# Graph attention with residual and layer norm: y of the first half ahead of the weight product

## The chip, the cores and the metric

The kernel runs on the 8 cores of one Trainium2 chip. Each core computes its own 16 of the 128 graphs; nothing is exchanged between cores. The metric is the device time of the slowest core, in microseconds, for one execution; the number shown is the median of 3 runs.

## What is computed

```python
# per graph: h [64, 384], adj [64, 64] of 0/1; dep_emb is the table row of type 1 where adj is 1
hi_t = einsum('bid,de->bie', h, W1_w[:HID])[:, :, None, :] + einsum('bijd,de->bije', dep_emb, W1_w[HID:]) + W1_b
hj_t = einsum('bjd,de->bje', h, W2_w[:HID])[:, None, :, :] + einsum('bijd,de->bije', dep_emb, W2_w[HID:]) + W2_b
relevance = sum(hi_t * hj_t, axis=-1)
A = softmax(where(adj, relevance, -1e9), axis=2)
h_syn = relu(einsum('bij,bjd->bid', A, h) @ gcn_w + gcn_b)
out = layernorm(x + h_syn @ Wo_w + Wo_b)
```

## The kernel before, in words

A core holds 1024 rows (16 graphs of 64 nodes) as two halves g = 0 and 1 of 512 rows; a half is 4 tiles of 128 rows (two graphs each), and the hidden size of 384 is 3 chunks of 128 (KC). Names:

- **m** is the product of the two weight matrices W1 and W2 (L783 to L801), so that relevance is x m x^T plus terms of one row, one column and a constant. A 385th column of m (`row_col`) carries the row term.
- **z** (z_by_rows, L803, and z_chunk, L819) is m applied to x^T of a half, in PSUM `col_ps` (3 banks, 512 columns each). ScalarE adds the column term `w2c1` on the way to `z_sb` (z_part, L399).
- **y** (y_tile, L827) is x times gcn_w, in PSUM `row_ps` (4 banks, one for each tile). gcn_hi and gcn_lo carry `row_col` as a 385th column, and a 386th of zeros, so column 384 of y is the row term, which VectorE picks out of `y_sb` (row_part, L579).
- **rel** (rel_part, L843) is the relevance, 24 small fp32 matmuls into `att_ps`; softmax runs on VectorE and ScalarE (soft_part, exp_part, attn_part); the first half's attention is transposed by VectorE (first_transpose), the second's by TensorE (transpose_part).
- **h** (h_part, L863) is the transposed attention times y; ReLU (relu_part) and a split (h_split); **out** (out_tile, out_by_chunk) is h times Wo; then residual, statistics, norm and store.

Each large product is in three passes: each operand is split into a high part (ScalarE or VectorE copy to fp32r) and a low part (difference, on VectorE or POOL), and hi*hi, hi*lo and lo*hi are added in PSUM (product, L763). So each weight or x chunk that lands passes through a `_hi` and then a `_lo` instruction before TensorE may use it all.

The order of the work on each engine is the order in which it is written; engines meet at semaphores. The transfers are all issued by SyncE, in the order of L277 to L293. PSUM has 8 banks: `att_ps` one, `col_ps` three, `row_ps` four; `m_ps` is a view of three banks of `row_ps`. TensorE in the order before: warm-up matmuls, the small matmul c1_row (L778), m, z(0), y(0) with the constant term (L913) behind its first tile, types_to_row (L919), rel(0), z(1), one tile of y(1), h(0), three tiles of y(1), rel(1), three tiles of out(0), the transposes, the last tile of out(0), h(1), out(1).

Of the kernel before, what the change touches and what calls it, by code (L numbers as in the profile page):

```python
# [16 lines left out]
WARM_UPS = (5, 1)  # L17


def adj_resnorm_kernel(  # L20
# [37 lines left out]
    with ctx:  # L58
# [260 lines left out]
        def _(pool):  # L319
# [13 lines left out]
            for k in range(KC):  # L333
                pool.wait_ge(gcn_hi_ready, k + 1)
                nc.gpsimd.tensor_tensor(gcn_lo[:, k, 0:HID], gcn_sb[:, k, :], gcn_hi[:, k, 0:HID].bitcast(F32),  # L335
                                        ALU.subtract).then_inc(gcn_lo_ready, 1)
# [37 lines left out]
        def _(act):  # L374
# [24 lines left out]
            def z_part(g):  # L399
                for c in range(KC):  # L400

                    act.wait_ge(z_done, KC * g + c + 1)
                    nc.scalar.activation(z_sb[:, c, :], col_ps[:, c, :], ACT.Identity,  # L403
                                         bias=w2c1[:, c:c + 1]).then_inc(z_ready, 1)

            def y_tile(g, t):
                act.wait_ge(y_done, TILES * g + t + 1)
                nc.scalar.activation(y_sb[g][:, t, :], row_ps[:, t, 0:YW], ACT.Identity).then_inc(y_ready, 1)  # L408
# [72 lines left out]
        def _(dve):  # L481
# [14 lines left out]
            for e in range(KC):  # L496
                dve.wait_ge(w2_in[e], 16)
                nc.vector.tensor_copy(w2T_hi[:, e, :], w2T_sb[:, e, :]).then_inc(w2_hi_ready, 1)  # L498
                if e == 0:
                    for c in range(KC):  # L500
                        o = slice(c * P, (c + 1) * P)
                        dve.wait_ge(w1_hi_ready, c + 1)
                        nc.vector.tensor_tensor(w1T_lo[:, 0, o], w1T_sb[:, 0, o], w1T_hi[:, 0, o].bitcast(F32),
                                                ALU.subtract).then_inc(w1_lo_ready, 1)
                else:
                    dve.wait_ge(w1_hi_ready, KC + e)
                    nc.vector.tensor_tensor(w1T_lo[:, e, :], w1T_sb[:, e, :], w1T_hi[:, e, :].bitcast(F32),
                                            ALU.subtract).then_inc(w1_lo_ready, 1)

            for c in range(KC):  # L510
                dve.wait_ge(x_hi_ready, c + 1)
                nc.vector.tensor_tensor(xT_lo[0][:, c, :], xT_sb[0][:, c, :], xT_hi[0][:, c, :].bitcast(F32),
                                        ALU.subtract).then_inc(x_lo_ready[0], 1)
# [570 lines left out]
```

## Time and profile before

| | us |
|---|---|
| median of 3 runs (72.56 to 72.63) | 72.62 |
| the profiled execution | 72.74 |
| its span, slowest core (core 6) | 70.6 |
| spans of the eight cores | 69.5 to 70.6 |
| TensorE matmul busy, core 6 | 59.9 (85%) |
| VectorE, ScalarE, POOL busy, core 6 | 41.7, 30.4, 30.5 |
| chain that ended last, share of TensorE | 71% |

The profiled execution took 2.1 us more than the span of its slowest core; that lies around the instructions. "PE" is TensorE's matmuls, "PEld" its weight loads, "DVE" VectorE, "ACT" ScalarE, "SP" SyncE. Matmuls overlap in the pipeline, so the distance from one start to the next is the cost of one, not the duration of its record. One fp32 matmul shows as two records.

### The profile page before, as it was taken

The numbers are of one execution on the slowest core, as the hardware profiler recorded it, in microseconds if no ns is written. First come the engines' busy times: TensorE is split into PE (matmuls) and PEld (weight loads), VectorE is DVE, ScalarE is ACT, GpSimd is POOL, SyncE is SP. The second block draws the span as 40 slices with busy tenths as digits, with TensorE's granted clock in tenths as the row PEclk, the third lists the DMA queues.
The fourth block names the chain that finished last, engine by engine and source line by source line (L and its number), as shares of the span: only waits on it lengthen the run. The fifth ranks groups of instructions, "written<-read, shape, count | busy, mean of one in ns | idle before, by whom it ended". The sixth has DMA issues, their size and how long they took to land.

```text
span 70.6 us, 1125 instructions; the slowest of 8 cores (69.5 to 70.6 us)
## 1 busy us (share of the span) xinstructions
PE 59.9 (85%) x391; PEld 54.9 (78%) x391; DVE 41.7 (59%) x115; ACT 30.4 (43%) x65; POOL 30.5 (43%) x41
## 2 busy tenths in 40 slices
PE   4990929999999999999999999999999999992000
PEld 4940819998889999788889999989999999990000
DVE  1150445659983340283792099969898687798600
ACT  5202126379275922207433676220803279546100
POOL 5305405003999386000006999970005490075600
PEclk9999955569999999999999999999999999999855
DMA  0798999999999620000000000000000000633660
GB/s 3 188 164 224 230 326 325 319 339 331 316 392 350 261 82 7 0 5 0 0 0 0 9 0 0 0 0 0 5 0 0 9 0 0 219 125 111 225 221 13
DMA packets 4102, 8.47 MB, mean 120 GB/s; under 512 B 573, under 2 KB 2942, under 8 KB 4094
## 3 DMA queue, kind: packets, MB, share of 16 engines
q1 hardware_dynamic: 4094, 8.36, 37.4%
q8 instruction: 5, 0.08, 0.4%
q14 instruction: 3, 0.02, 0.2%
HBM read 6.79 MB, written 1.57 MB: 118 GB/s over the span
## 4 chain that ended last, share of the span: by engine, by line
PE 71%; DMA 9%; DVE 5%; SPq 3%; issue 3%; POOL 2%; ACT 1%; POOLq 0%
PE row_ps L765 12%; PE row_ps L766 12%; PE row_ps L767 11%; DMA w1T_sb<-in_w21T_dram 9%; PE col_ps L859 8%; PE att_ps L839 5%; PE col_ps L765 3%; PE col_ps L811 3%; PE col_ps L766 3%; PE col_ps L767 3%; PE col_ps L815 3%; PE col_ps L810 3%; DVE res L627 2%; POOL rstd L358 2%; PE row_ps L897 1%
## 5 line engine op out<-in xcount | busy, mean ns | idle before, releaser
L351 POOL TENSOR_TENSOR xb<-xb,wo_b_sb 128x384 f32<-128x384 f32 x8 | 9.6, 1230 | 10.1 <-DVE attnT L576 10.1
L358 POOL TENSOR_TENSOR rstd<-var_eps,minus_half 128x1 f32<-128x1 f32 x8 | 4.6, 583 | 11.6 <-DVE var_eps L642 11.6
L765 PE MATMUL row_ps<-gcn_hi,xT_hi 128*128 128x386 f32 x24 | 8.3, 346 | 0.0
L766 PE MATMUL row_ps<-gcn_lo,xT_hi 128*128 128x386 f32 x24 | 8.1, 339 | 0.0
L767 PE MATMUL row_ps<-gcn_hi,xT_lo 128*128 128x386 f32 x24 | 8.1, 338 | 0.0
L408 ACT ACTIVATE y_sb<-row_ps 128x386 f32<-128x386 f32 x8 | 4.0, 494 | 6.6 <-PE row_ps L767 6.6
L600 DVE TENSOR_TENSOR h_lo<-h_sb,h_hi 128x512 fp32r<-128x512 f32 x6 | 6.3, 1056 | 0.4 <-ACT h_hi L433 0.2
L330 POOL TENSOR_TENSOR w2T_lo<-w2T_sb,w2T_hi 128x386 fp32r<-128x386 f32 x3 | 3.0, 1009 | 6.2 <-DVE w2T_hi L498 6.2
L859 PE MATMUL col_ps<-attnT,y_sb 128*128 128x128 f32 x48 | 5.7, 275 | 0.0
L859 PEld LDWEIGHTS col_ps<-attnT,y_sb 128*128 128x128 f32 x48 | 5.6, 192 | 0.0
L429 ACT ACTIVATE h_sb<-col_ps,gcn_b_sb 128x512 f32<-128x512 f32 x6 | 4.1, 688 | 3.1 <-PE col_ps L859 3.1
L627 DVE TENSOR_TENSOR res<-row_ps,xb 128x384 f32<-128x384 f32 x8 | 4.4, 553 | 1.7 <-PE row_ps L767 0.9
L403 ACT ACTIVATE z_sb<-col_ps,w2c 128x512 f32<-128x512 f32 x6 | 3.9, 684 | 3.5 <-PE col_ps L767 2.4
L335 POOL TENSOR_TENSOR gcn_lo<-gcn_sb,gcn_hi 128x384 fp32r<-128x384 f32 x3 | 2.8, 969 | 5.4 <-ACT gcn_hi L394 5.4
L438 ACT ACTIVATE normed<-res,shift,rstd 128x384 f32<-128x384 f32 x6 | 4.0, 702 | 2.5 <-POOL shift L363 2.5
L413 ACT ACTIVATE expd<-masked,neg_max 128x64 f32<-128x64 f32 x8 | 2.7, 337 | 5.6 <-DVE neg_max L555 5.6
L765 PEld LDWEIGHTS row_ps<-gcn_hi,xT_hi 128*128 128x128 f32 x24 | 4.5, 189 | 0.1
L766 PEld LDWEIGHTS row_ps<-gcn_lo,xT_hi 128*128 128x128 f32 x24 | 4.5, 189 | 0.1
L596 DVE CAST h_hi<-h_sb 128x512 fp32r<-128x512 f32 x4 | 2.5, 627 | 3.4 <-ACT h_sb L429 3.4
L767 PEld LDWEIGHTS row_ps<-gcn_hi,xT_lo 128*128 128x128 f32 x24 | 4.5, 188 | 0.0
L632 DVE BATCH_NORM_STATS2 stats<-res 128x6 f32<-128x384 f32 x8 | 4.5, 560 | 0.0
L765 PE MATMUL row_ps<-wo_hi,h_hi 128*128 128x384 f32 x12 | 4.3, 354 | 0.0
(109 smaller groups left out, 151.9 us busy)
## 6 DMA issues: line engine op xcount, KB each, us to landing
xb<-in_xn_dram SPq DMA_DIRECT2D x2, 768.0 KB, 14.8
out_dram<-normed SPq DMA_DIRECT2D x8, 192.0 KB, 2.0
xT_sb<-in_xT_dram SPq DMA_DIRECT2D x3, 256.0 KB, 7.4
xT_sb<-in_xT_dram SPq DMA_DIRECT2D x1, 768.0 KB, 11.5
w2T_sb<-in_w21T_dram SPq DMA_DIRECT2D x3, 192.0 KB, 4.8
w1T_sb<-in_w21T_dram SPq DMA_DIRECT2D x3, 192.0 KB, 6.0
gcn_sb<-in_gcn_w_dram SPq DMA_DIRECT2D x1, 576.0 KB, 9.7
normed<-in_w2n_dram SPq DMA_DIRECT2D x1, 576.0 KB, 10.4
```

Source lines behind the costliest of these rows:

```text
L351: nc.gpsimd.tensor_tensor(xb[g][:, t, :], xb[g][:, t, :], wo_b_sb[:], ALU.add).then_inc(xb_ready, 1)
L358: nc.gpsimd.tensor_tensor(rstd[:, t:t + 1], var_eps[:, t:t + 1], minus_half[:, t:t + 1], ALU.pow).then_inc(rstd_ready, 1)
L408: nc.scalar.activation(y_sb[g][:, t, :], row_ps[:, t, 0:YW], ACT.Identity).then_inc(y_ready, 1)
L429: nc.scalar.activation(h_sb[:, c, :], col_ps[:, c, :], ACT.Relu, bias=gcn_b_sb[:, c:c + 1]).then_inc(relu_done, 1)
L438: nc.scalar.activation(normed[g][:, t, :], res[:, t, :], ACT.Identity, bias=shift[:, t:t + 1], scale=rstd[:, t:t + 1]).then_inc(norm_done, 1)
L600: nc.vector.tensor_tensor(h_lo[g][:, c, :], h_sb[:, c, :], h_hi[g][:, c, :].bitcast(F32), ALU.subtract).then_inc(h_lo_ready, 1)
L627: nc.vector.tensor_tensor(res[:, t, :], row_ps[:, t, 0:HID], xb[g][:, t, :], ALU.add).then_inc(res_ready, 1)
L632: nc.vector.bn_stats(stats[:, t, :], res[:, t, :]).then_inc(stats_ready, 1)
L765: nc.tensor.matmul(out_ap, hi_l, hi_r, start=first, stop=False)
L766: nc.tensor.matmul(out_ap, hi_l, lo_r, start=False, stop=False)
L767: return nc.tensor.matmul(out_ap, lo_l, hi_r, start=False, stop=last)
L859: mm = nc.tensor.matmul(col_ps[:, c, o], y_sb[g][:, t, c * P:(c + 1) * P], attnT[:, o], start=True, stop=True)
```

## The change

Loads: SyncE issues gcn_w in three chunks, each followed by the same chunk of x of the first half, then w2e_emb, the six weight chunks, w1e_emb, and the rest as before. TensorE runs y(0) first, chunk by chunk over the hidden size, for all four tiles (y_by_chunk), with 384 columns; then m, in `col_ps`; then c1_row; then z(0), which now goes to three banks of `row_ps` (`z_ps[0]`) and from there to `h_sb`; then 12 small matmuls (row_terms: x of a tile, stationary, times the one column `row_col`, into four columns of the free bank of `row_ps`), which take the place of column 384 of y(0). The second half's z is cut: its chunk 0 runs ahead of rel(0), its chunks 1 and 2 behind it; two tiles of y(1) run ahead of h(0) and two behind it.

```diff
-WARM_UPS = (5, 1)
+WARM_UPS = 8
...
-        z_sb = sb("z_sb", [P, KC, TOK])
+        z_last = sb("z_last", [P, KC, TOK])
         h_sb = sb("h_sb", [P, KC, TOK])
+        z_sb = (h_sb, z_last)
...
-        m_ps = row_ps[:, 0:KC, 0:YW]
+        m_ps = col_ps[:, :, 0:YW]
+        z_ps = (row_ps[:, 1:TILES, :], col_ps)
+        row_term_ps = row_ps[:, 0, 0:TILES]
...
-            sp.dma_start(w1e_emb_sb[:], w1e_emb).then_inc(w1e_emb_in, 16)
+            for k in range(KC):
+                sp.dma_start(gcn_sb[:, k, :], gcn_w[:, k, :]).then_inc(gcn_in[k], 16)
+                sp.dma_start(xT_sb[0][:, k, :], xT[0, :, k, :]).then_inc(x0_in[k], 16)
             sp.dma_start(w2e_emb_sb[:], w2e_emb).then_inc(w2e_emb_in, 16)
             for e in range(KC):
                 sp.dma_start(w2T_sb[:, e, 0:HID], w21T[:, e, 0, :]).then_inc(w2_in[e], 16)
                 sp.dma_start(w1T_sb[:, e, :], w21T[:, e, 1, :]).then_inc(w1_in[e], 16)
-            for c in range(KC):
-                sp.dma_start(xT_sb[0][:, c, :], xT[0, :, c, :]).then_inc(x0_in[c], 16)
-            sp.dma_start(gcn_sb[:], gcn_w).then_inc(gcn_in, 16)
+            sp.dma_start(w1e_emb_sb[:], w1e_emb).then_inc(w1e_emb_in, 16)
...
+            for k in range(KC):
+                act.wait_ge(gcn_in[k], 16)
+                nc.scalar.activation(gcn_hi[:, k, 0:HID], gcn_sb[:, k, :], ACT.Identity).then_inc(gcn_hi_ready, 1)
+                act.wait_ge(x0_in[k], 16)
+                nc.scalar.activation(xT_hi[0][:, k, :], xT_sb[0][:, k, :], ACT.Identity).then_inc(x_hi_ready, 1)
+            w1_part(0)
+            w1_part(1)
+            y_tile(0, 0)
+            y_tile(0, 1)
+            w1_part(2)
+            y_tile(0, 2)
+            y_tile(0, 3)
...
+            z_part(1, 0)
             exp_part(0)
-
-            z_part(1)
+            z_part(1, 1)
+            z_part(1, 2)
             y_tile(1, 0)
+            y_tile(1, 1)
             relu_part(0)
-            for t in range(1, TILES):
-                y_tile(1, t)
+            y_tile(1, 2)
+            y_tile(1, 3)
...
-                dve.wait_ge(y_ready, TILES * (g + 1))
-                nc.vector.tensor_scalar(row_term[:], y_sb[g][:, :, HID:HID + 1].rearrange("p t o -> p (t o)"),
-                                        c1c2[:, 0:1], None, ALU.add).then_inc(row_ready, 1)
+                if g == 0:
+                    dve.wait_ge(row_term_done, 1)
+                    column = row_term_ps
+                else:
+                    dve.wait_ge(y_ready, TILES * GROUPS)
+                    column = y_sb[g][:, :, HID:HID + 1].rearrange("p t o -> p (t o)")
+                nc.vector.tensor_scalar(row_term[:], column, c1c2[:, 0:1], None, ALU.add).then_inc(row_ready, 1)
...
+            y_by_chunk(0)
+
+            for e in range(KC):
+                pe.wait_ge(w2_hi_ready, e + 1)
+                pe.wait_ge(w1_lo_ready, e + 1)
                 pe.wait_ge(w2_lo_ready, e + 1)
...
+            pe.wait_ge(emb1_ready, 1)
+            nc.tensor.matmul(c1_row_ps, emb1[:], w1e_emb_sb[:, 0:HID], start=True, stop=True).then_inc(c1_row_done, 1)
...
+            def row_terms():
+
+                pe.wait_ge(row_col_ready, 1)
+                for t in range(TILES):
+                    o = slice(t * P, (t + 1) * P)
+                    for k in range(KC):
+                        mm = nc.tensor.matmul(row_term_ps[:, t:t + 1], xT_sb[0][:, k, o], row_col[:, k, :],
+                                              start=(k == 0), stop=(k == KC - 1))
+                mm.then_inc(row_term_done, 1)
...
             z_by_rows(0)
-
-            pe.wait_ge(pad_zeroed, 3)
-            pe.wait_ge(row_lo_ready, 1)
-            for t in range(TILES):
-                y_tile(0, t)
-                if t == 0:
-                    constant_term()
+            row_terms()
+            constant_term()
+
+            pe.wait_ge(m_lo_ready, KC)
+            z_chunk(1, 0)
             pe.wait_ge(c1c2_ready, 1)
             types_to_row()
             rel_part(0)
-            for c in range(KC):
-                z_chunk(1, c)
-            pe.wait_ge(y_ready, 1)
+            z_chunk(1, 1)
+            z_chunk(1, 2)
+            pe.wait_ge(pad_zeroed, 3)
+            pe.wait_ge(row_lo_ready, 1)
+            pe.wait_ge(row_ready, 1)
             y_tile(1, 0)
+            y_tile(1, 1)
             h_part(0)
-            for t in range(1, TILES):
-                y_tile(1, t)
+            y_tile(1, 2)
+            y_tile(1, 3)
```

VectorE and POOL follow: x_lo of the first half comes first on VectorE, then w2e_emb's products and the splits of the weights, then emb1; POOL forms gcn_lo ahead of w2T_lo.

The loads on SyncE, before. L280 and L281 are the weight chunks, L283 the three chunks of x of the first half, L284 gcn_w:

```order
L277 DMA w1e_emb_sb<-in_w1e_emb_dram 65x385
L278 DMA w2e_emb_sb<-in_w2e_emb_dram 128x260
L280 DMA w2T_sb<-in_w21T_dram 128x384
L281 DMA w1T_sb<-in_w21T_dram 128x384
L280 DMA w2T_sb<-in_w21T_dram 128x384
L281 DMA w1T_sb<-in_w21T_dram 128x384
L280 DMA w2T_sb<-in_w21T_dram 128x384
L281 DMA w1T_sb<-in_w21T_dram 128x384
L283 DMA xT_sb<-in_xT_dram 128x512 x3
L284 DMA gcn_sb<-in_gcn_w_dram 128x1152
```

And in the changed kernel, the same place:

```order
L283 DMA gcn_sb<-in_gcn_w_dram 128x384
L284 DMA xT_sb<-in_xT_dram 128x512
L283 DMA gcn_sb<-in_gcn_w_dram 128x384
L284 DMA xT_sb<-in_xT_dram 128x512
L283 DMA gcn_sb<-in_gcn_w_dram 128x384
L284 DMA xT_sb<-in_xT_dram 128x512
L285 DMA w2e_emb_sb<-in_w2e_emb_dram 128x260
L287 DMA w2T_sb<-in_w21T_dram 128x384
L288 DMA w1T_sb<-in_w21T_dram 128x384
L287 DMA w2T_sb<-in_w21T_dram 128x384
```

The last weight chunk (L288, third time) was the 8th transfer and is now the 13th.

TensorE behind z(0), before (L815 ends z(0), L765 to L767 are one chunk of a tile of y(0), L913 is the constant term). Nine rows of y(0) stand ahead of L913 and 27 behind it; then come L919, rel(0) (L839) and z(1):

```order
L815 MATMUL col_ps<-xT_hi0,m_lo 128x512 x3
L765 MATMUL row_ps<-gcn_hi,xT_hi0 128x386
L766 MATMUL row_ps<-gcn_lo,xT_hi0 128x386
L767 MATMUL row_ps<-gcn_hi,xT_lo0 128x386
...
L913 MATMUL att_ps<-c12,ones 128x3
...
L919 MATMUL att_ps<-ident,type_col 1x2x64
L839 MATMUL att_ps<-xT_sb0,z_sb 64x64 x24
L765 MATMUL col_ps<-xT_hi1,m_hi 128x512
```

And in the changed kernel (L849 is row_terms, L939 the constant term, L865 rel(0)):

```order
L831 MATMUL row_ps<-xT_hi0,m_lo 128x512 x3
L849 MATMUL row_ps<-row_col,xT_sb0 128x1 x12
L939 MATMUL att_ps<-c12,ones 128x3
L770 MATMUL col_ps<-xT_hi1,m_hi 128x512
L771 MATMUL col_ps<-xT_lo1,m_hi 128x512
L772 MATMUL col_ps<-xT_hi1,m_lo 128x512
...
L945 MATMUL att_ps<-ident,type_col 1x2x64
L865 MATMUL att_ps<-xT_sb0,h_sb 64x64 x24
L770 MATMUL col_ps<-xT_hi1,m_hi 128x512
```

The 36 matmuls of y(0) are gone from here, 12 small ones are new, and a third of z(1) stands ahead of rel(0).

## Rows read from the trace of the kernel before

**Rows 1.** Cores: span and mean granted TensorE clock, two of the eight.

```profile
core 3: 70.4 us, clock 0.964
...
core 6: 70.6 us, clock 0.923
```

**Rows 2.** Chain that ended last, core 6: start us, us, what.

```profile
13.23 0.32 PE row_ps L767
...
15.99 0.23 PE col_ps L810
...
22.26 0.18 PE row_ps L765
...
28.84 0.31 PE att_ps L919 x2
...
30.86 0.43 PE col_ps L765
...
38.92 2.68 PE col_ps L859 x24
...
48.08 0.37 PE row_ps L765
...
53.04 0.44 PE att_ps L853 x4
```

**Rows 3.** Windows of core 6: stretch, length, busy us per engine (x), PEclk, DMA share, GB/s.

```profile
9.00:10.00 1.00, 0.04 (x1) 0.00 (x0) 0.32 (x1) 0.52 (x1) 0.00 (x0) 0.50 1.04 332
13.00:14.00 1.00, 1.00 (x5) 1.00 (x5) 0.69 (x1) 0.02 (x1) 0.00 (x0) 0.50 0.92 293
```

**Rows 4.** Timeline of core 3, ScalarE in the opening: start, us, instruction, wait.

```profile
10.88 0.52 ACT L385 ACTIVATE w1T_hi<-w1T_sb 128x384 fp32r<-128x384 f32 x1 [1.62 <-DMA w1T_sb<-in_w21T_dram]
12.13 1.96 ACT L388 ACTIVATE xT_hi<-xT_sb 128x512 fp32r<-128x512 f32 x3 [0.73 <-DMA xT_sb<-in_xT_dram]
```

**Rows 5.** Timeline of core 3, TensorE, the first z matmul.

```profile
14.61 0.47 PE L810 MATMUL col_ps<-xT_hi,m_hi 128*128 128x512 f32 x1 [0.72 <-ACT m_hi L391]
```

**Rows 6.** Timeline of core 6, VectorE, two low parts in the opening.

```profile
9.68 0.56 DVE L507 TENSOR_TENSOR w1T_lo<-w1T_sb,w1T_hi 128x384 fp32r<-128x384 f32 x1 [1.79 <-ACT w1T_hi L385]
...
14.95 0.69 DVE L512 TENSOR_TENSOR xT_lo<-xT_sb,xT_hi 128x512 fp32r<-128x512 f32 x1 [1.21 <-ACT xT_hi L388]
```

**Rows 7.** Core 3: issue of gcn_w; then its KB and us to landing.

```profile
6.00 1.34 SPq L284 DMA_DIRECT2D gcn_sb<-in_gcn_w_dram  x1
gcn_sb<-in_gcn_w_dram SPq DMA_DIRECT2D x1, 576.0 KB, 9.1
```

**Rows 8.** The same two rows of core 5.

```profile
5.89 0.47 SPq L284 DMA_DIRECT2D gcn_sb<-in_gcn_w_dram  x1
gcn_sb<-in_gcn_w_dram SPq DMA_DIRECT2D x1, 576.0 KB, 8.4
```

**Rows 9.** Timeline of core 1, weight loads around the constant term.

```profile
21.78 0.37 PEld L913 LDWEIGHTS att_ps<-c,ones 128*128 128x128 f32 x2
22.07 0.19 PEld L765 LDWEIGHTS row_ps<-gcn_hi,xT_hi 128*128 128x128 f32 x1
22.18 0.19 PEld L766 LDWEIGHTS row_ps<-gcn_lo,xT_hi 128*128 128x128 f32 x1
```

**Rows 10.** Timeline of core 6, VectorE between the two halves.

```profile
24.02 0.16 DVE L543 TENSOR_REDUCE c1c<-att_ps 128x1 f32<-128x3 f32 x1 [2.30 <-PE att_ps L913]
...
24.76 0.68 DVE L547 TENSOR_REDUCE type_col<-adj_sb 128x1 f32<-128x512 int32 x1
...
34.93 2.64 DVE L576 STREAM_TRANSPOSE attnT<-attn 32x128 f32<-32x128 f32 x8
...
43.60 2.81 DVE L600 TENSOR_TENSOR h_lo<-h_sb,h_hi 128x512 fp32r<-128x512 f32 x2
46.92 0.37 DVE L582 TENSOR_SCALAR row_term<-y_sb,c1c 128x4 f32<-128x4 f32 x1 [0.51 <-ACT y_sb L408]
...
51.25 0.87 DVE L566 TENSOR_TENSOR attn<-expd,exp_inv 64x256 f32<-64x256 f32 x2
```

More of the change, by code:

```diff
@@ L201, in adj_resnorm_kernel @@
         y_done, y_ready = sem("y_done"), sem("y_ready")
+        row_term_done = sem("row_term_done")
         row_ready = sem("row_ready")
@@ L331, in _ @@
                                         ALU.subtract).then_inc(w2_lo_ready, 1)
[L333 to L336, printed above, removed]
             for c in range(KC):
@@ L397, in _, with z_part @@
                 nc.scalar.activation(xT_hi[1][:, c, :], xT_sb[1][:, c, :], ACT.Identity).then_inc(x_hi_ready, 1)
[L399 to L408, printed above, removed]
+            def z_part(g, c):
+                act.wait_ge(z_done, KC * g + c + 1)
+                nc.scalar.activation(z_sb[g][:, c, :], z_ps[g][:, c, :], ACT.Identity,
+                                     bias=w2c1[:, c:c + 1]).then_inc(z_ready, 1)
             def exp_part(g):
@@ L441, in _ @@
             act.wait_ge(w2c1_ready, KC)
-            z_part(0)
+            for c in range(KC):
+                z_part(0, c)
             act.wait_ge(gcn_b_in, 16)
@@ L484, in _ @@
                 nc.vector.memset(padded[:, :, HID + 1:YW], 0.0).then_inc(pad_zeroed, 1)
-            dve.wait_ge(w1e_emb_in, 16)
-            nc.vector.tensor_copy(emb1[:], w1e_emb_sb[:, HID:HID + 1].to_broadcast([DEP, P])).then_inc(emb1_ready, 1)
+            for k in range(KC):
+                dve.wait_ge(x_hi_ready, k + 1)
+                nc.vector.tensor_tensor(xT_lo[0][:, k, :], xT_sb[0][:, k, :], xT_hi[0][:, k, :].bitcast(F32),
+                                        ALU.subtract).then_inc(x_lo_ready[0], 1)
             dve.wait_ge(w2e_emb_in, 16)
@@ L498, in _ @@
                 nc.vector.tensor_copy(w2T_hi[:, e, :], w2T_sb[:, e, :]).then_inc(w2_hi_ready, 1)
[L499 to L513, printed above, removed]
+                dve.wait_ge(w1_hi_ready, e + 1)
+                nc.vector.tensor_tensor(w1T_lo[:, e, :], w1T_sb[:, e, :], w1T_hi[:, e, :].bitcast(F32),
+                                        ALU.subtract).then_inc(w1_lo_ready, 1)
+            dve.wait_ge(w1e_emb_in, 16)
+            nc.vector.tensor_copy(emb1[:], w1e_emb_sb[:, HID:HID + 1].to_broadcast([DEP, P])).then_inc(emb1_ready, 1)
             for c in range(KC):
@@ L809, in z_by_rows @@
                         o = slice(c * P, (c + 1) * P)
-                        nc.tensor.matmul(col_ps[:, c, :], m_hi[:, k, o], xT_hi[g][:, k, :], start=(k == 0), stop=False)
-                        nc.tensor.matmul(col_ps[:, c, :], m_hi[:, k, o], xT_lo[g][:, k, :], start=False, stop=False)
+                        nc.tensor.matmul(z_ps[g][:, c, :], m_hi[:, k, o], xT_hi[g][:, k, :], start=(k == 0), stop=False)
+                        nc.tensor.matmul(z_ps[g][:, c, :], m_hi[:, k, o], xT_lo[g][:, k, :], start=False, stop=False)
                     pe.wait_ge(m_lo_ready, k + 1)
@@ L814, in z_by_rows @@
                         o = slice(c * P, (c + 1) * P)
-                        mm = nc.tensor.matmul(col_ps[:, c, :], m_lo[:, k, o], xT_hi[g][:, k, :], start=False, stop=(k == KC - 1))
+                        mm = nc.tensor.matmul(z_ps[g][:, c, :], m_lo[:, k, o], xT_hi[g][:, k, :], start=False, stop=(k == KC - 1))
                         if k == KC - 1:
```

77 lines of the change are left out of this document (39 added, 38 removed).

## The prediction

> **What bounds the kernel now.** I read the spans of the cores first: they lie between 69.5 and 70.6 us, so the time is that of whichever core has the worst opening or the worst end [rows 1]. The chain of waits of core 6 comes next. From 15.99 us, where z(0) begins, TensorE is followed without a gap through z(0), y(0), rel(0), z(1), h(0) and out(0) [rows 2]. So behind the start of z(0), which I call Z, every us of TensorE's work is a us of time, unless a new wait takes its place. Ahead of Z the windows tell another story: TensorE is 0.04 us busy in the us from 9.00, while the DMA engines are full at 332 GB/s, and at 13.00 it is busy all the time at a granted clock of 0.50, which is the 1.2 GHz level [rows 3]; its matmuls of 386 columns start 0.32 us apart there [rows 2], against 0.177 later. The opening is bound by landings and partly by the clock.
>
> So the change has two sides. It takes work out of the full stretch behind Z, and it puts that work and its data ahead of m, which z(0) needs. What counts is how far Z moves.
>
> **What leaves the stretch behind Z.** From 22.26 to 28.84 lie the 36 matmuls of y(0) and the constant term [rows 2], 6.58 us. The constant term costs two weight loads, 0.22 us (next paragraph), which leaves 6.36 us, 0.177 us for each matmul. Gain 6.36 us. The rest of the reordering (z(1) chunk 0 ahead of rel(0), y(1) two and two) moves TensorE's work without adding any. The 384 columns in place of 386 are nothing here.
>
> **What comes in: the row terms.** Twelve fp32 matmuls, each with its own 128x128 of x as the stationary operand and one moving column. The trace of before has no such run. The nearest is the constant term, 128x128 stationary with three columns: the second load of its two begins at most 0.29 us before the next instruction's, and the loads of that stretch at 22.07 and 22.18 follow each other in 0.11 us [rows 9]. An fp32 matmul is two records, so 12 are 24 loads: 24 x 0.11 = 2.64 us. Lower bound, if a load hid wholly: the 24 half-size fp32 matmuls of rel(0) take 1.71 us (30.86 less 28.84 and 0.31 for L919 [rows 2]), so 12 like them 0.86 us. Upper bound: L919's two records in 0.31 us [rows 2], 0.155 each, so 3.7 us. I take 2.64, since load size and kind are the same there. The Trainium skill (TensorE: Matmul & The Clock Gate, section LDWEIGHTS) has a load of P columns take P / 1.2 ns, whatever the moving side; the estimate from that is 24 x 107 ns = 2.6 us, and the trace's 0.11 us agrees. The same page (section Wait — 56ns, not 53.3ns?) has a floor of about 25 ns from start to start for matmuls with few columns; by that alone 24 would be 0.6 us. No run of such matmuls stands in this trace, and the rival on cheap row terms below is the mechanism.
>
> **Where Z goes.** I work it out on core 3, whose last weight chunk was in by 10.88, whose gcn_w landed at 6.00 + 9.1 = 15.1, and whose z(0) began at 14.61 [rows 4, 5, 7].
>
> The order of SyncE's queue gives the bytes. A weight chunk and a chunk of gcn_w are 192 KB, a chunk of x 256 KB, w2e_emb 130, w1e_emb 98. Before, the last weight chunk ended the first 1380 KB; now the last chunk of x of the first half ends the first 1344. So it should land where the weight chunk did, at about 10.9. Then 0.65 us for its high part (three in 1.96 [rows 4]), 0.69 for its low part [rows 6], and the eight matmuls with the low parts, 1.4: y(0) ends at 13.6. The four with both high parts are hidden in the wait for the low part. Then m, 27 matmuls: 4.8 us, to 18.4, if no weights are late.
>
> Are they? The last weight chunk now ends the first 2626 KB; before, gcn_w ended the first 2724 and landed at 15.1. A difference of 98 KB is 0.3 us at 332 GB/s [rows 3], so 14.8; the rows of gcn_w are now 1.5 KB in place of 4.6, so I put it at 15.0. Then ScalarE 0.52 [rows 4], VectorE 0.56 [rows 6], and nine matmuls 1.6: m ends at 17.7 by that line. On this core the two lines are within 0.7 us, and the later counts, 18.4.
>
> Next, c1_row is no longer in the idle opening but between m and z(0). The 24 records of h(0) with 128 columns take 2.68 us [rows 2], 0.11 each, so two with 384 columns take 0.67 us. At 1.2 GHz it would be twice that, 1.3; nothing is the lower bound, if the wait for the first part of m_hi covers it. I take 0.67, for the first part of m_hi is formed while m's last six matmuls run. Z is then 19.1, 4.5 us later than 14.61.
>
> **New waits behind Z.** With z(0), row terms, the constant term, a third of z(1), L919 and rel(0), h(0) begins 20.8 us behind Z: 38.92 - 15.99 = 22.93 [rows 2], less 6.36, plus 2.64, plus 1.6 for one tile of y(1) that now stands ahead of it. The first attention, transposed, is ready 6.7 us behind rel(0) (34.93 + 2.64 = 37.57 against 30.86 [rows 2, 10]). What now stands between is two thirds of z(1), 4.2 us, and two tiles of y(1), 3.2, together 7.4. So h(0) is covered with 0.7 us to spare. c1c2 to type_col takes VectorE 1.4 us (24.02 to 25.44 [rows 10]) and has the 2.1 us of z(1)'s first chunk over it. Behind h(0) there are now two tiles of y(1), not three: out(0) may begin 2.68 + 3.2 + 1.7 = 7.6 us behind the start of h(0), and h_lo ends 7.5 behind it (43.60 + 2.81 = 46.41 [rows 10] against 38.92). That is just covered. But the softmax of the second half starts on VectorE behind h_lo, and from row_term to attn takes 5.2 us (46.92 to 52.12), so its end is 12.7 us behind the start of h(0); the transposes ask for it at 7.6 + 4.96 (53.04 - 48.08) = 12.6. I charge 0.2 us, zero to 0.7.
>
> **The sum.** Core 3: + 4.5 - 6.36 + 2.64 + 0.2 = + 1.0, a span of 71.4. Core 6 had the latest Z, and by the same steps its Z is at 19 to 19.5, + 3.0 to + 3.5 against 15.99: that makes - 0.5 to 0.0, and its span 70.1 to 70.6. Core 3 is the upper end and core 6 the lower; I take the slowest core as + 0.7, 71.3, nearer to core 3's figure, because the slowest of eight is asked for. The profiled execution took 72.74, and + 0.7 gives 73.4; the median shown is 0.12 lower, so I predict 73.3 us. What separates a difference from no change in this kernel is about 0.2%, 0.15 us.
>
> **Rivals.**
> - Faster, because the transfers come sooner. The opening is DMA's, and core 5's gcn_w landed at 5.89 + 8.4 = 14.3 [rows 8], 0.8 us ahead of core 3's. If on all cores the last weight chunk is there by 14.0 and y(0) is over by 12.3, Z is 14.0 + 1.1 + 1.6 + 0.67 = 17.4: + 2.8 - 3.5 = - 0.7 on core 3, and the time 71.9 to 72.2. It decides from a last landing of about 14.8 down, with y(0) over by 12.8. For it speaks that x and gcn_w have longer rows or are asked for first; against it, that the same engines were already full in the windows. 0.20.
> - No change: the gain and the shift of Z cancel within 0.15 us, 72.5 to 72.8. That is a Z of about 18.3 on cores like core 3. 0.12.
> - Slower by more, because of the clock. y(0) comes in three bursts with waits for landings between them, and core 6 shows what follows an idle us: the clock stays at 0.50 for 5 us [rows 3]. If 12 matmuls of y(0) and 9 of m run at 0.32 in place of 0.177, Z moves by 21 x 0.143 = 3.0 us less the 0.7 to 1.5 of waits that they fill; the time is 74.5 to 75. Against it: core 3's mean granted clock is 0.964 to core 6's 0.923 [rows 1], so such a stretch is short on it. 0.12.
> - Faster, because the row terms are cheap, 0.86 us or less in place of 2.64: 73.3 - 1.8 = 71.5. 0.05.
> - That the change doesn't do what it says is excluded by the order of instructions: y(0) stands ahead of m, with its loads ahead.
>
> **How the numbers follow.** My forecast has 0.51; its own range is 72.9 to 74.2. Slower: 0.51 + 0.12 = 0.63. Within 0.2%: 0.12. Faster: 0.20 + 0.05 = 0.25. The range for 8 in 10 takes in the even case, most of the faster transfers and the lighter part of the clock's: 72.1 to 74.4.
>
> **What would show it.** In the profile after: no matmuls of y(0) behind z(0) (certain). The row terms as 24 records in some 2.6 us. The first z matmul at 18.5 to 19.5 us on most cores. The last weight chunk landing at 14.5 to 15.5. c1_row 0.7 us in front of z(0), TensorE without idle from the last chunk of y(0) on. h(0) 20.8 us behind Z, and a wait of a few tenths before the transposes of the second half. Wrong it would be if Z were below 18.3 on the slowest core, if the row terms took under 1.5 us, or if a wait of over 0.5 us stood before h(0) or out(0).

## The result, and the profile after

The changed kernel took 77.2 us (median of 4 runs, 75.99 to 77.89); the kernel before, run beside it, 72.62. The ratio is 1.0534, with a 95% interval of 1.047 to 1.060: slower by 3.9 us by that ratio and 4.6 by the medians, where 0.7 was forecast. The profiled execution took 75.99 us. Two of the four executions ran in a slower state, in which the cores of one die show lower clocks, and the ratio and its interval leave such executions out. In the profiled execution all eight cores are longer than in the kernel before, by 1.1 to 4.1 us; four of them:

```profile
core: us from the first to the last instruction, mean granted TensorE clock
core 0: 73.0 us, clock 0.966
...
core 5: 73.8 us, clock 0.949
core 6: 72.2 us, clock 0.973
core 7: 73.2 us, clock 0.951
```

Core 5 was the slowest. Its TensorE in order of time, from the first matmul of m to the transposes of the second half (start, duration, line and operation, idle time before it):

```profile
13.84 0.41 PE L770 MATMUL col_ps<-w2T_hi,w1T_hi 128*128 128x386 f32 x1 [0.55 <-POOL w2T_lo L340]
...
25.59 2.73 PE L849 MATMUL row_ps<-row_col,xT_sb 128*128 128x1 f32 x24
28.18 0.36 PE L939 MATMUL att_ps<-c,ones 128*128 128x3 f32 x2
28.41 0.51 PE L770 MATMUL col_ps<-xT_hi,m_hi 128*128 128x512 f32 x1
28.73 0.62 PE L771 MATMUL col_ps<-xT_lo,m_hi 128*128 128x512 f32 x1
...
31.71 0.59 PE L772 MATMUL col_ps<-xT_hi,m_lo 128*128 128x512 f32 x1
32.23 0.38 PE L945 MATMUL att_ps<-ident,type_col 128*1 128x128 f32 x2
...
41.74 2.84 PE L885 MATMUL col_ps<-attnT,y_sb 128*128 128x128 f32 x24
...
50.11 0.42 PE L770 MATMUL row_ps<-wo_hi,h_hi 128*128 128x384 f32 x1 [0.62 <-issue]
...
55.88 0.30 PE L879 MATMUL att_ps<-ident,attn 128*128 128x128 f32 x1 [0.84 <-DVE attn L567]
```

Read against the forecast, the upper half is as expected: m begins at 13.84, z(0) at 19.0, the row terms are 24 records in 2.6 us (25.59 to 28.18). Two things are not. The nine matmuls of z(1) chunk 0 start up to 0.43 us apart and take 3.8 us, from 28.41 to 32.23; on core 6 they take 2.3 (28.23 to 30.49). And h(0), out(0) and the transposes are at 41.74, 50.11 and 55.88, so that the transposes come 14.1 us behind h(0), with idle time before out(0) and before them. The forecast had 12.6 plus 0.2.

The windows (busy time of each engine, then the granted clock, DMA's share and GB/s) show the first of the two:

```profile
core 5: us, PE busy (x) PEld busy (x) DVE busy (x) ACT busy (x) POOL busy (x), PEclk, DMA share, GB/s
26.00:28.00 2.00, 2.00 (x20) 2.00 (x20) 0.00 (x0) 1.75 (x4) 0.00 (x0) 1.00 0.42 169
28.00:29.00 1.00, 1.00 (x7) 0.96 (x8) 0.41 (x2) 0.00 (x0) 0.00 (x0) 0.86 0.03 12
29.00:30.00 1.00, 1.00 (x3) 0.71 (x3) 1.00 (x3) 0.00 (x0) 0.51 (x1) 0.50 0.00 0
30.00:31.00 1.00, 1.00 (x4) 0.80 (x3) 0.97 (x3) 0.00 (x0) 1.00 (x1) 0.50 0.00 0
...
core 6: us, PE busy (x) PEld busy (x) DVE busy (x) ACT busy (x) POOL busy (x), PEclk, DMA share, GB/s
...
29.00:30.00 1.00, 1.00 (x6) 0.80 (x5) 0.96 (x4) 0.00 (x0) 0.68 (x1) 1.00 0.00 0
```

Behind the row terms the granted clock of core 5 goes from 1.00 to 0.50, the 1.2 GHz level, for over 3 us. TensorE has no idle time there: its busy time is 1.00 in each us. What it did before was 2.6 us of weight loads with one moving column behind each. Cores 2 and 7 show the same, the other five do not. From z(0) to h(0) these three cores take 22.65 to 22.73 us and the other five 21.15, so it costs 1.5 to 1.6 us where it happens.

The second is on VectorE and GpSimd (POOL). What stands before out(0) and the transposes on core 5:

```profile
41.41 9.47 POOL L356 TENSOR_TENSOR xb<-xb,wo_b_sb 128x384 f32<-128x384 f32 x8 [9.23 <-issue]
...
43.55 1.06 DVE L601 CAST h_hi<-h_sb 128x512 fp32r<-128x512 f32 x1 [2.29 <-ACT h_sb L437]
44.65 1.38 DVE L605 TENSOR_TENSOR h_lo<-h_sb,h_hi 128x512 fp32r<-128x512 f32 x1
45.96 1.23 DVE L601 CAST h_hi<-h_sb 128x512 fp32r<-128x512 f32 x1
47.22 2.79 DVE L605 TENSOR_TENSOR h_lo<-h_sb,h_hi 128x512 fp32r<-128x512 f32 x2
49.93 0.97 DVE L588 TENSOR_SCALAR row_term<-y_sb,c1c 128x4 f32<-128x4 f32 x1
...
54.86 0.87 DVE L567 TENSOR_TENSOR attn<-expd,exp_inv 64x256 f32<-64x256 f32 x2
```

The last h_lo ends at 50.01 and out(0), which needs it, starts at 50.11; attn ends at 55.73 and the transposes start at 55.88. VectorE's chain sets both. GpSimd adds the output bias to x (L356) beside it, 9.5 us in all. In the kernel before, core 6, the same stretch began like this:

```profile
38.76 2.84 PE L859 MATMUL col_ps<-attnT,y_sb 128*128 128x128 f32 x24
37.71 9.56 POOL L351 TENSOR_TENSOR xb<-xb,wo_b_sb 128x384 f32<-128x384 f32 x8 [10.08 <-DVE attnT L576]
40.57 0.43 DVE L596 CAST h_hi<-h_sb 128x512 fp32r<-128x512 f32 x1 [3.00 <-ACT h_sb L429]
```

There the additions began 1.05 us ahead of h(0), and attn was ready 13.4 us behind h(0) (38.76 to 52.12 [rows 10]). They start when attnT is ready, which in the changed kernel is only 0.3 us ahead of h(0). So they also end later, 9.1 us behind h(0) in place of 8.5, and attn is ready 14.0 us behind h(0). Two instructions are longer for it: the first h_hi takes 1.06 us in place of 0.43, and row_term 0.97 in place of 0.37. (Cores 3 and 5 of the kernel before already had an h_hi of 1.3 us and attn ready at 13.5.) On both of these cores row_term ends within 0.02 us of GpSimd's last addition (47.29 and 47.27 before, 50.90 and 50.88 now), and attn is ready 4.85 us behind that addition.

### The profile page after: what moved, and what is told of

Same layout as the page of the kernel before. It is cut to its first block, busy times and chain, and to the rows that moved or that the text cites. A ratio compares the mean times of both kernels' runs of the same rounds, so it can differ in the third digit from the quotient of the medians.

```text
span 73.8 us, 1183 instructions; the slowest of 8 cores (71.2 to 73.8 us)
## 1 busy us (share of the span) xinstructions
PE 62.5 (85%) x419; PEld 56.5 (76%) x419; DVE 45.0 (61%) x113; ACT 30.3 (41%) x63; POOL 31.2 (42%) x41
## 4 chain that ended last, share of the span: by engine, by line
PE 49%; DVE 17%; DMA 10%; ACT 5%; POOL 5%; issue 4%; SPq 3%; POOLq 0%; DVEq 0%
DMA xT_sb<-in_xT_dram 10%; PE col_ps L770 6%; PE col_ps L771 6%; PE col_ps L772 6%; DVE h_lo L605 6%; PE col_ps L885 5%; PE row_ps L849 3%; DVE h_hi L601 3%; PE row_ps L826 3%; PE row_ps L831 3%; PE row_ps L827 3%; PE att_ps L865 2%; PE row_ps L772 2%; PE row_ps L771 2%; PE row_ps L770 2%
## 5 line engine op out<-in xcount | busy, mean ns | idle before, releaser
L356 POOL TENSOR_TENSOR xb<-xb,wo_b_sb 128x384 f32<-128x384 f32 x8 | 9.5, 1219 | 9.2 <-issue 9.2
L496 DVE TENSOR_TENSOR xT_lo<-xT_sb,xT_hi 128x512 fp32r<-128x512 f32 x3 | 2.1, 692 | 8.4 <-ACT xT_hi L397 8.4
L345 POOL TENSOR_TENSOR xT_lo<-xT_sb,xT_hi 128x512 fp32r<-128x512 f32 x3 | 3.8, 1295 | 3.8 <-ACT xT_hi L410 3.8
L391 ACT ACTIVATE y_sb<-row_ps 128x384 f32<-128x384 f32 (+1 forms) x8 | 3.7, 485 | 3.4 <-PE row_ps L772 3.4
L340 POOL TENSOR_TENSOR w2T_lo<-w2T_sb,w2T_hi 128x386 fp32r<-128x386 f32 x3 | 3.8, 1260 | 2.6 <-DVE w2T_hi L509 2.6
L348 POOL TENSOR_TENSOR wo_lo<-wo_sb,wo_hi 128x1152 fp32r<-128x1152 f32 x1 | 2.7, 2685 | 5.0 <-DVE wo_hi L546 5.0
L601 DVE CAST h_hi<-h_sb 128x512 fp32r<-128x512 f32 x4 | 3.1, 785 | 2.7 <-ACT h_sb L437 2.7
L777 PE MATMUL col_ps<-ones 128*128 128x128 f32 x16 | 3.8, 431 | 1.0 <-DVE ones L491 1.0
L415 ACT ACTIVATE z_last<-col_ps,w2c 128x512 f32<-128x512 f32 x3 | 2.0, 681 | 5.6 <-PE col_ps L772 5.6
L777 PEld LDWEIGHTS col_ps<-ones 128*128 128x128 f32 x16 | 3.5, 330 | 1.0 <-DVE ones L491 1.0
L770 PE MATMUL col_ps<-xT_hi,m_hi 128*128 128x512 f32 x9 | 4.2, 472 | 0.0
```

The costliest lines, as they stand in the source:

```text
L356: nc.gpsimd.tensor_tensor(xb[g][:, t, :], xb[g][:, t, :], wo_b_sb[:], ALU.add).then_inc(xb_ready, 1)
L601: nc.vector.tensor_copy(h_hi[g][:, c, :], h_sb[:, c, :]).then_inc(h_hi_ready, 1)
L770: nc.tensor.matmul(out_ap, hi_l, hi_r, start=first, stop=False)
L777: nc.tensor.matmul(col_ps[:, 0, 0:P], ones[:], ones[:], start=True, stop=True)
```

## The experiments

Twelve runs in three groups (e1 to e4, e5 to e8, e9 to e12; e8 and e12 are one kernel, and e11 is the changed kernel itself), each group beside the kernel before on one chip, where that had medians of 73.24, 74.25 and 74.06 us. On the chips of the last two groups a third granted clock, 0.81, stood for some us between 16 and 37 us in kernels with the row terms and without (e5 to e9 and e12), so their times scatter more. Times are compared within one group. The changed kernel stands in the last group alone (e11); where a run of another group is held against it, that goes by the two ratios to the kernel before, from two chips, and by the traces. The Trainium skill (TensorE: Matmul & The Clock Gate, section Seeing it yourself) names a peak-current limit that takes a whole die to 13/16 of the clock, 0.81, under dense matmuls on three or more of its cores. The rows show that number, but not always on a whole die: in e12's trace cores 0 and 1 have it and cores 2 and 3 do not.

One reading goes through all the traces. Where the one-column row terms run one behind another, the granted clock falls to 0.50 behind them: on three of eight cores of the changed kernel, on each of two chips, and on all eight in the traces of e5, e6 and e7. In the other kernels (before, e1 to e4, e8 to e10, e12) no core is at 0.50 between 16 and 37 us.

**e1, row terms with 128 moving columns.** VectorE copies row_col into 128 columns; only column 0 of each result is used.

```
-nc.tensor.matmul(row_term_ps[:, t:t + 1], xT_sb[0][:, k, o], row_col[:, k, :], ...)
+nc.tensor.matmul(row_wide_ps[:, t, :], xT_sb[0][:, k, o], row_wide[:, k, :], ...)
```

> The row terms with 128 moving columns (the row column repeated, formed by one VectorE copy of 384 columns) in place of one. The loads are the same 24, and in the changed kernel the 24 records took 2.6 us; the matmuls of h(0), with 128 columns, take 0.11 us each too. Theory (one-column matmuls let the clock fall behind them): the records still take 2.6 to 2.8 us, no core shows 0.50 behind them, the nine matmuls of z(1) chunk 0 take 2.1 us on every core, and the slowest span is 1.5 to 2.5 us below the changed kernel's, some 71.5 to 72.3, a time near 74. Rival (the clock falls for a reason that has nothing to do with how many columns move): two or three cores still show 0.50 at 28 to 32 us and the time stays at 76 to 77.5.

76.3 us (76.06 to 76.33), ratio 1.0419 (1.037 to 1.047), 1.1% below the changed kernel's, about 0.8 us; the two intervals touch at 1.047. On core 5:

```profile
26.45 2.84 PE L853 MATMUL row_ps<-res,xT_sb 128*128 128x128 f32 x24
29.13 0.28 PE L943 MATMUL att_ps<-c,ones 128*128 128x3 f32 x2
29.27 0.48 PE L774 MATMUL col_ps<-xT_hi,m_hi 128*128 128x512 f32 x1
29.58 0.40 PE L775 MATMUL col_ps<-xT_lo,m_hi 128*128 128x512 f32 x1
```

and in its windows the us behind them:

```profile
29.00:30.00 1.00, 1.00 (x8) 0.91 (x7) 0.55 (x2) 0.00 (x0) 0.00 (x0) 1.00 0.02 6
```

128 times the columns take 2.7 us against 2.6, so the weight loads set the row terms' time. And the clock stays at 1.00 on all eight cores between 16 and 37 us; from 29.58 on the matmuls behind are 0.23 us apart. In its four runs no core's mean clock is below 0.962, and each run of the changed kernel has one at 0.932 to 0.949. So the clock did what the theory said. The time did not: the slowest span is 74.2 us, not 71.5 to 72.3, and 76.3 us lies where the rival had it. Five of the changed kernel's eight cores had not lost the clock, the slowest of them at 73.0 us beside 73.8, so no more than about 0.8 us was there to gain; and 1.6 us of idle time still stand before the transposes, 14.3 us behind h(0).

**e2, eleven of the twelve row-term matmuls left out.** The row term of the first half is then incomplete.

> Eleven of the twelve row term matmuls are left out, so the row term of the first half is not the reference's. If only their own time counts: 2.4 us less than the changed kernel on every core, some 74 to 74.5. Theory (they also let the clock fall): no 0.50 behind z(0) on any core, and 4 us less on the slowest, some 72.5 to 73.3. In both the waits before out(0) and before the second half's transposes should stay, some 1.5 us together.

73.24 us (72.91 to 73.95, 10 runs), ratio 1.0005 (0.996 to 1.005). Clock 1.00 from 16 to 36 us on all cores. So the row terms cost the changed kernel 5.3% less 0.05%, 3.8 us: 2.4 of their own (z(0) to h(0) takes 18.7 us in place of 21.15 on a core without the drop) and the rest behind them, about what the drop costs. The waits before out(0) and the transposes stay (0.72 and 0.83 us on core 0).

**e3, the row terms one by one between z(0)'s 512-column matmuls.**

```
+nc.tensor.matmul(z_ps[g][:, c, :], m_hi[:, k, o], xT_hi[g][:, k, :], ...)
+if k >= 1:
+    row_term_step(6 * (k - 1) + 2 * c)
```

> The twelve row term matmuls stand one by one between the 512-column matmuls of z(0) (chunks 1 and 2). Theory (the clock needs moving columns, and a load hides behind a long matmul): no core at 0.50 behind z(0), and the twelve cost 0.6 to 1.6 us in place of 2.6, since a 512-column matmul of 0.232 us has room for one more load of 0.11; time 72.5 to 73.8. Rival (only the number of loads counts for both): still 2.6 us, and the clock falls as before; 76 to 77.

75.81 us (75.64 to 75.98), ratio 1.0357 (1.031 to 1.041). The timeline of core 4:

```profile
22.07 0.28 PE L820 MATMUL row_ps<-row_col,xT_sb 128*128 128x1 f32 x2
22.21 0.48 PE L838 MATMUL row_ps<-xT_lo,m_hi 128*128 128x512 f32 x1
22.52 0.28 PE L820 MATMUL row_ps<-row_col,xT_sb 128*128 128x1 f32 x2
22.66 0.47 PE L835 MATMUL row_ps<-xT_hi,m_hi 128*128 128x512 f32 x1
```

Two neighbours of z(0) are 0.45 us apart in place of 0.23: each row-term matmul adds 0.22 us wherever it stands, 2.7 for twelve, not the 0.6 to 1.6 of the theory. Between wide matmuls they leave the clock at 1.00 on all cores from 16 us on, where the rival had it fall. Their own time was not hidden in this way; the clock's was saved.

**e4, the kernel before with only the new order of the second half** (z(1) chunk 0 ahead of rel(0), two tiles of y(1) on each side of h(0)).

```
+z_chunk(1, 0)
 types_to_row()
 rel_part(0)
...
 y_tile(1, 0)
+y_tile(1, 1)
 h_part(0)
```

> The kernel before with nothing but the second half's order of the changed kernel: z(1) chunk 0 ahead of rel(0), y(1) two tiles ahead of h(0) and two behind. Theory (this order brings the waits before out(0) and the transposes, since VectorE's split of h and second softmax are not covered by three tiles of y): 1 to 1.7 us slower than before, 73.6 to 74.3, with idle time of TensorE before out(0) and the transposes. Rival (those waits come from y(0) and m having moved): no difference, 72.5 to 72.8. My prediction's figure was 0.2 us.

74.41 us (74.4 to 75.38), ratio 1.0185 (1.014 to 1.023): the order alone costs 1.35 us by that ratio, 1.2 by the medians. Core 5:

```profile
39.35 2.84 PE L861 MATMUL col_ps<-attnT,y_sb 128*128 128x128 f32 x24
...
47.50 0.42 PE L767 MATMUL row_ps<-wo_hi,h_hi 128*128 128x384 f32 x1 [0.40 <-issue]
...
53.27 0.63 PE L855 MATMUL att_ps<-ident,attn 128*128 128x128 f32 x4 [0.84 <-DVE attn L568]
```

The transposes come 13.9 us behind h(0), against 14.1 before [rows 2], although 1.6 us of work has left that stretch. On every core the additions of GpSimd begin 0.56 us ahead of h(0) and attn is ready 13.8 us behind it, so VectorE sets this stretch once the third tile of y(1) has left. The tile costs its 1.6 us ahead of h(0), where TensorE is full, and gives 0.2 back.

**e5, the changed kernel with one tile of y(1) ahead of h(0) and three behind.**

> The changed kernel with y(1) tile 1 put back behind h(0), on TensorE and on ScalarE. Theory A (the waits behind h(0) of about 1.6 us come from the third tile of y(1) that no longer covers VectorE's chain there, and the first attention is just in time for h(0)): h(0) starts only 0.3 to 0.6 us earlier, because it now waits for attnT, and no wait of more than 0.2 us stands before out(0) or the transposes, which begin 14.1 us behind h(0); the time falls by 0.4 to 0.7 us, ratio to the kernel before 1.043 to 1.048. Rival B (the waits come from VectorE being slowed by GpSimd's additions, whatever TensorE does): the waits of 0.6 and 1.0 us stay, and the time rises by about 1 us. Rival C (h(0) is not held by attnT at all): h(0) starts 1.6 us earlier, ratio 1.030 to 1.035.

78.62 us (77.55 to 79.23) beside 74.25, ratio 1.067 (1.053 to 1.081). The trace of core 0 answers the question, the time does not. The waits before out(0) and the transposes are gone, and another has come (waits of TensorE: what waited, for whom, us in total):

```profile
PE col_ps L885 <- DVE attnT L577: 0.9, 1, 0.9
```

(The row reads: 0.9 us in all, once, 0.9 the longest.) On all eight cores h(0) now waits 0.9 to 1.0 us for the first attention, because rel(0) still stands behind z(1) chunk 0. So both moves have to go back together. The expected gain of 0.4 to 0.7 us is not seen, and the ratio is above the changed kernel's; all cores had mean clocks of 0.905 to 0.935 in that trace, and the changed kernel was not run on this chip, so the size stays open.

**e6, the whole order behind the row terms as before** (rel(0) ahead of all of z(1), one tile and three), constant term ahead of the row terms.

> The changed kernel with the whole order behind the row terms as in the kernel before: rel(0) ahead of all of z(1), one tile of y(1) ahead of h(0) and three behind. The constant term goes ahead of the row terms, which cover the way of c1c2. Theory A (the new order of the second half costs 1.3 to 1.6 us, as it did in the kernel before with that order alone): h(0) starts 19.2 us behind z(0) without a wait, no wait before out(0) or the transposes, the time falls by 1.3 to 1.6 us, ratio 1.031 to 1.037. The clock can still fall behind the row terms; then rel(0), with its narrow matmuls, runs in the slow stretch, and the loss of 1.0 to 1.6 us on some cores stays. Rival B (the order costs nothing once y(0) is early): ratio as the changed kernel's, 1.047 to 1.060.

76.68 us (76.26 to 77.24), ratio 1.042 (1.030 to 1.054), above the 1.031 to 1.037 expected, with an interval that holds both theories. The traces hold to the first: on core 4 the transposes start 14.07 us behind h(0) (41.14 to 55.21), and on no core is there a wait before out(0) or before them. z(0) to h(0) takes 21.6 to 23.1 us, not 19.2. The clock is at least part of that, in the windows of core 4:

```profile
30.00:32.00 2.00, 2.00 (x46) 2.00 (x47) 1.30 (x3) 0.00 (x0) 0.62 (x1) 0.68 0.00 0
32.00:34.00 2.00, 2.00 (x11) 1.60 (x8) 1.46 (x4) 0.15 (x1) 0.00 (x0) 0.50 0.00 0
```

rel(0) stands directly behind the row terms now and takes 2.45 us in place of 1.7; z(1) begins at 0.50.

**e7, GpSimd adds the bias to 2 of 384 columns.** The output bias is left out in the other columns.

```
-nc.gpsimd.tensor_tensor(xb[g][:, t, :], xb[g][:, t, :], wo_b_sb[:], ALU.add)
+nc.gpsimd.tensor_tensor(xb[g][:, t, 0:2], xb[g][:, t, 0:2], wo_b_sb[:, 0:2], ALU.add)
```

> The changed kernel in which GpSimd adds the output bias to only two columns of every tile of x in place of 384, so the output lacks the bias in the others, and GpSimd's 9.5 us beside VectorE's chain behind h(0) shrink to under 2. Theory A (VectorE works more slowly beside GpSimd, which makes its chain from h_hi to attn late): the last h_lo takes under 1 us in place of 2.79, row_term 0.37 in place of 0.97, the waits before out(0) and the transposes go, the transposes begin 12.6 us behind h(0), the time falls by 1.3 to 1.7 us, ratio 1.030 to 1.037. Rival B (the chain is late for another reason, such as relu on ScalarE): VectorE's durations stay, and the ratio is 1.047 to 1.060.

77.4 us (76.62 to 77.6), ratio 1.042 (1.027 to 1.057), an interval that holds both theories. The timeline of core 4 does not:

```profile
41.72 1.24 POOL L356 TENSOR_TENSOR xb<-xb,wo_b_sb 128x2 f32<-128x2 f32 x8 [9.23 <-issue]
...
43.85 0.43 DVE L601 CAST h_hi<-h_sb 128x512 fp32r<-128x512 f32 x1 [2.27 <-ACT h_sb L437]
44.31 0.69 DVE L605 TENSOR_TENSOR h_lo<-h_sb,h_hi 128x512 fp32r<-128x512 f32 x1
...
46.31 0.69 DVE L605 TENSOR_TENSOR h_lo<-h_sb,h_hi 128x512 fp32r<-128x512 f32 x1 [0.24 <-ACT h_hi L441]
48.64 0.23 DVE L588 TENSOR_SCALAR row_term<-y_sb,c1c 128x4 f32<-128x4 f32 x1 [1.64 <-ACT y_sb L391]
...
42.04 2.84 PE L885 MATMUL col_ps<-attnT,y_sb 128*128 128x128 f32 x24
54.59 0.60 PE L879 MATMUL att_ps<-ident,attn 128*128 128x128 f32 x4
```

Alone, h_lo takes 0.69 us in place of 1.38, h_hi 0.43 in place of up to 1.24, row_term 0.23 in place of 0.97. On all eight cores attn is ready 11.7 us behind h(0), and TensorE comes to the transposes at 12.55 without a wait, the 12.6 that the prediction had for it. So the waits behind h(0) in the changed kernel are VectorE slowed by GpSimd, in a stretch that has lost a tile: with the tile back in its place (e6) they are gone too, although GpSimd adds its 384 columns. The Trainium skill (SBUF — State Buffer, section SBUF: two separate sides) has the two engines share a pair of SBUF ports, held by one of them for a whole instruction while the other stands still. The rows agree: h_lo beside GpSimd takes twice its time alone.

**e8 and e12, y(0) early, no row and constant terms, the order of the second half as before**, the same kernel on two chips; **e9, the kernel before with the same terms taken out.** The terms add one number to all entries of a row that its softmax takes in, so the result stands without them.

```
-row_part(0)
...
-masked = rel_kept + row_mask
+masked = rel_kept + neg_mask[:, g]
...
-constant_term()
-row_terms()
```

> The changed kernel's opening with the kernel before's order of the second half, and without any row term or constant term: what they add is one number for all entries of a row that the softmax takes in, so the result does not depend on them. Theory A (y ahead of m is worth its move of z(0), the loss lay in the row terms, the clock behind them and the order of the second half): 2.6 us of row terms, 1.0 to 1.6 of clock and 1.3 to 1.6 of order are gone, the ratio is 0.975 to 0.985. Rival B (the opening itself loses as much as the 36 matmuls bring): ratio 0.995 to 1.005.

> The kernel without row terms, with y(0) ahead of m and the order of the second half as before, once more, beside the same cut of the kernel before. Its ratio was 0.9885 with a wide interval. Theory A (y(0) ahead of m is worth the 36 matmuls less the shift of z(0), 6.4 less 4.5 to 5 us, less 0.9 us of new wait for the type flag or z(0)'s last part ahead of rel(0)): ratio to the kernel before 0.978 to 0.990. Rival B: the earlier figure was the chip's, ratio 0.995 to 1.005.

> The kernel before with only the row term and the constant term taken out, which the softmax cancels; y(0) stays behind z(0). Theory A (what beats the kernel before is y(0) ahead of m, not the absence of the terms, which cost TensorE only 0.3 us here): ratio 0.992 to 1.002, and slower than the kernel with y(0) early by 0.8 us or more. Rival B (the gain is that of leaving the terms out): the two kernels have the same time within 0.3 us.

e8: 73.19 us (72.97 to 74.02) beside 74.25, ratio 0.9885 (0.977 to 0.9997). e12: 73.19 (72.05 to 73.73) beside 74.06 (73.45 to 74.43); the ratio of the medians is 0.988. e9: 74.35 (73.43 to 75.02), ratio of the medians 1.004. For e9 and e12 there is no interval, and the ranges overlap in part; by medians and by the fastest runs (72.05, 73.43, 73.45) e12 is ahead of both by 0.9 to 1.4 us. This points to y(0) ahead of m as what gains, and not to the absence of the terms, which were cheap where they stood before; but e9's trace has the granted clock of 0.81 on all eight cores and e12's on two, so the size is not settled. On core 2 of e12 a wait of 1.1 us for type_col is still in front of rel(0). By medians this is the one version of the study that comes out ahead of both kernels.

**e10, wide row terms and the old order together; e11, the changed kernel again.**

> Two edits of this study together on the changed kernel: the row terms with 128 moving columns (which kept the clock at 1.00 behind them) and the order of the second half as in the kernel before. Theory (clock and order are two separate losses, which add up): against the changed kernel of the same call the time falls by 0.8 to 1.2 us for the clock and by 1.3 to 1.6 us for the order, 2.1 to 2.8 us in all, and what is left over the kernel before is near the + 0.5 to + 1.0 us that the moved y(0) and 2.6 us of row terms give by themselves, a ratio of 1.007 to 1.024. No core shows a granted clock of 0.50 behind the row terms, and no wait stands before out(0) or the transposes. Rival (the losses overlap): the ratio stays above 1.03.

> The changed kernel once more, unedited, beside its variants and on another chip than its first measurement. Expected: a ratio of 1.047 to 1.065 to the kernel before; z(0) to h(0) 21 to 24 us, waits of 0.6 to 0.8 us before out(0) and the transposes, which begin 14.2 us behind h(0); GpSimd's additions of the output bias beside h_hi and h_lo; a granted clock of 0.50 behind the row terms on some or all cores. If the ratio comes out below 1.04, what the experiments are held against has to be changed.

e11: 77.69 us (77.0 to 78.46), ratio 1.051 (1.034 to 1.068), as in its first measurement and on another chip. Cores 4, 5 and 7 fall to 0.50 behind the row terms; core 4:

```profile
28.00:30.00 2.00, 2.00 (x13) 1.81 (x13) 0.88 (x3) 0.29 (x1) 0.00 (x0) 0.77 0.00 0
30.00:32.00 2.00, 2.00 (x7) 1.51 (x6) 1.97 (x3) 0.00 (x0) 1.97 (x1) 0.50 0.00 0
```

e10: 75.26 us (73.75 to 75.47), 2.4 below e11 by medians and 3.25 by the lowest runs. No core is below 1.00 between 16 and 37 us, and there is no wait behind h(0). The traces show the two losses add up: z(0) to h(0) takes 19.55 us on all cores, against 21.2 on five cores of e11 and 22.7 on its three with the drop, 1.6 us for the order and 1.5 for the clock; and the transposes are 14.1 us behind h(0) in e10 and 14.1 to 14.25 in e11. What is left over the kernel before is less certain: 1.2 us by the medians (ratio 1.016), while the two lowest runs, 73.75 and 73.98, lie among that kernel's 73.45 to 74.43. By the traces, a core like core 3 has z(0) 4.5 us later and 3.5 less from z(0) to h(0), + 1.0, the prediction's figure for it.

## Why the prediction was right in its sign and wrong in its size

- **What leaves, 6.36 us: right.** No matmul of y(0) stands behind z(0).
- **Where Z goes, 4.5 us later on core 3 (19.1): right in the sum, in part by luck.** z(0) begins at 19.10 on core 3, 4.49 later than before, and at 19.0 on core 5 and 19.3 on core 0, on core 0 4.55 later. But the path was not the one that counted in the forecast. On core 3 y(0) ends at about 12.8, not 13.6, and TensorE then waits 0.67 us for the low part of a weight chunk (w1T_lo), where the forecast had no wait; m ends at 18.75, not 18.4. c1_row takes 0.35 us, half of the 0.67 allowed, and that cancels it.
- **The rival on a slow opening came in part, and cost little.** On cores 0, 1 and 4 the twelve matmuls of y(0)'s first chunk start 0.31 to 0.36 us apart, but they fill waits for x. m begins at 13.8 to 14.0 there and at 13.0 to 13.8 on the others, and runs at 0.177 us per matmul.
- **The row terms' own time, 2.64 us: right.** 2.6 measured, and e3 gives 0.22 for each.
- **What the row terms do to the work behind them: put at nothing, and missed.** The sum costed them by their duration alone. I looked for a falling clock only in the opening, behind idle time, because there the kernel before showed it [rows 3]. It fell behind the row terms with TensorE busy all the time: 1.5 to 1.6 us on three cores, 0.8 us of the kernel's time by e1. The Trainium skill (TensorE: Matmul & The Clock Gate, section Why this matters for your kernels) ties a drop in the middle of a kernel to idle time between bursts of matmuls. The rows here show a drop with none, and the measurement decides.
- **New waits behind Z, "I charge 0.2 us, zero to 0.7": the step that failed.** Measured: 0.62 to 0.74 us of idle time before out(0) and 0.84 before the transposes, 1.5 together, and the transposes 14.1 to 14.25 us behind h(0), not 12.8. A wait of over 0.5 us before out(0) was one of the prediction's own signs of being wrong. The charge took VectorE's durations from the rows of before as fixed: h_lo at 7.5 us behind h(0), 5.2 more to attn, 12.7. On core 5 it was 8.3 and 5.7, 14.0. Of these 1.3 us, 0.6 are the first h_hi and 0.6 row_term, both held up by GpSimd's additions, which had moved 0.7 us later against h(0); the rest is a reading, for the chain of [rows 2] has h(0) at 38.92 and the timeline, from which VectorE's rows come, at 38.76. The wait of 0.51 us ahead of row_term in the kernel before [rows 10] was for the last tile of y(1), and leaving it out was right. e7 shows that without the additions the transposes start at the 12.6 that TensorE's work alone gives.
- **The reordering "moves TensorE's work without adding any": true and beside the point.** e4 prices it at 1.35 us. The tile moved ahead of h(0) costs 1.6 us there and gives 0.2 or less back behind.

On core 0, where the clock stayed up, the account closes: the start of z(0) + 4.55 us, from there to h(0) - 1.86 (23.01 to 21.15; forecast - 2.1), from h(0) to the transposes + 0.14 (forecast - 1.3), from the transposes to the end + 0.47, together + 3.3, 69.7 to 73.0. On core 3, the one the forecast was worked out on, the first three are + 4.49, - 1.86 and + 0.14, but its end is 0.57 shorter: + 2.2, 70.4 to 72.6, where + 1.0 was forecast. The end is 16.9 to 18.7 us long in the two traces, and what sets it was not traced. Core 5 loses 1.6 us more than core 0 to the clock and has 0.8 of it back in its other stretches, which makes the 73.8. The runs without a profile had slowest cores of 74.6 to 75.8 us; why their loss is larger than that of the profiled one was not traced.

Open stay: why the clock falls on three cores of eight in one execution and on all eight in another (e5 to e7, on another chip), with the same row terms; and what e5 is worth in time.

## What to carry to other kernels

Cost a run of tiny matmuls twice: by its weight loads, and by the clock that the work behind it gets. In e1 128 moving columns cost 0.1 us more than one, and the clock stayed at 1.00; better still, ask whether the term is needed. Before moving work from behind a stage to ahead of it, compare it with TensorE's slack in the stage that it leaves: here attn was ready 0.8 us ahead of the transposes (52.12 and 52.88 on core 6), and the tile is 1.6. And a duration on VectorE is one beside whatever GpSimd did then; if either moves, price it at both.
